# Attention pass of a graph network: the turned maxima come back two groups late, the weighting three, the additions four

**Profiler page.** The page is one execution under the profiler, slowest core; times in us unless marked ns, Lnnn a source line. Parts: engine busy times, 40 slices in busy tenths (PEclk is TensorE's granted clock), DMA queues, the critical chain, the costliest instruction groups (busy, mean ns, idle before and its releaser), DMA issues. The chain is left out here.

```text
span 10354.6 us, 150516 instructions
## 1 busy us (share of the span) xinstructions
PE 5312.5 (51%) x31508; PEld 4556.5 (44%) x31509; DVE 7033.8 (68%) x23201; ACT 3456.5 (33%) x10808; POOL 6854.6 (66%) x6988
## 2 busy tenths in 40 slices
PE   4444444446666666666667444444446444444442
PEld 4444434445555555555555333333334333333331
DVE  4877787776766666666666666666664666666666
ACT  1344334435666666666654111111112000000001
POOL 3777777775555565556642777777773777777773
PEclk8666666667988889888887555555557555555555
DMA  6777877773222222222241222222223222222224
GB/s 158 218 232 230 237 233 230 231 221 91 78 78 78 78 79 78 78 78 78 78 78 40 53 53 53 53 53 53 53 53 43 53 53 53 53 53 53 53 53 49
DMA packets 848530, 1013.74 MB, mean 98 GB/s; under 512 B 389818, under 2 KB 680214, under 8 KB 847865
## 3 DMA queue, kind: packets, MB, share of 16 engines
q0 software_dynamic: 276992, 682.58, 26.2%
q1 hardware_dynamic: 514633, 321.44, 10.5%
q10 hardware_dynamic: 56752, 7.85, 0.5%
HBM read 757.74 MB, written 253.64 MB: 98 GB/s over the span
## 5 line engine op out<-in xcount | busy, mean ns | idle before, releaser
L1621 POOL DMA_INDIRECT c_g<-ltab,c_rec x3520 | 3340.8, 949 | 1156.2 <-issue 993.7
L1654 PE MATMUL c_psA<-c_g,c_hot 128*128 128x128 f32 x7040 | 1823.0, 441 | 2666.5 <-DVE c_hot L1699 2666.5
L1654 PEld LDWEIGHTS c_psA<-c_g,c_hot 128*128 128x128 f32 x7040 | 1567.5, 328 | 2921.6 <-DVE acc L1696 2855.8
L1000 POOL DMA_INDIRECT a_g<-kvtab,a_row x1760 | 1799.6, 1022 | 1219.0 <-ACT a_row L1008 783.3
L539 POOL DMA_INDIRECT acc<-kvtab,ks x1664 | 1670.8, 1004 | 506.8 <-issue 500.4
L1674 DVE SCALAR_TENSOR_TENSOR c_junk<-iota,c_rec,regA 128x128 f32<-128x128 f32 x3520 | 1030.0, 348 | 1055.5 <-DMA c_g<-ltab,c_rec 1054.6
L1629 ACT COPY c_rec<-records 128x8 f32 (+1 forms) x880 | 173.0, 197 | 3970.4 <-DVE c_hot L1699 3959.4
L1696 DVE TENSOR_TENSOR acc<-acc,c_psA 128x128 f32 x3520 | 987.5, 281 | 534.3 <-issue 492.5
L1699 DVE TENSOR_SCALAR c_hot<-iota,c_rec,c_gate 128x128 f32<-128x128 f32 x3520 | 1214.6, 346 | 0.0
L1043 ACT ACTIVATE a_wv<-a_g,a_wv 128x64 f32<-128x64 f32 x3520 | 881.1, 332 | 0.0
L612 PE MATMUL e_psT<-ident,e_rec 128*96 128x128 f32 x1664 | 384.3, 392 | 950.7 <-ACT e_rec L562 936.7
(11 more groups left out here) (226 smaller groups left out, 9142.7 us busy)
## 6 DMA issues: line engine op xcount, KB each, us to landing
kvtab<-acc SPq DMA_DIRECT2D x416, 512.0 KB
c_g<-ltab,c_rec POOLq DMA_INDIRECT x3520
e_rec<-in_edge_attr SPq DMA_DIRECT2D x103, 512.0 KB
a_g<-kvtab,a_row POOLq DMA_INDIRECT x1760
acc<-kvtab,ks POOLq DMA_INDIRECT x1664
ltab<-s_trow SPq DMA_DIRECT2D x28, 451.5 KB
kvtab<-n_kv SPq DMA_DIRECT2D x14, 899.5 KB, 4.7
a_cut<-breaks SPq DMA_DIRECT2D x440, 4.0 KB
```

What stands on the lines that cost most here:

```text
L1000: nc.gpsimd.indirect_dma_start(out=g[r][:, j, :], out_offset=None, in_=kvtab2, in_offset=bass.IndirectOffsetOnAxis(row[r][:, j:j + 1].bitc ...
L1621: nc.gpsimd.indirect_dma_start(out=g[r][:, j, :], out_offset=None, in_=ltab, in_offset=bass.IndirectOffsetOnAxis(rec[r][:, j, 0:1].bitcast ...
L1654: m = nc.tensor.matmul(psA[r][:, j * D:(j + 1) * D], hot[r % 2][:, j, :], g[r][:, j, 0:D], start=True, stop=True)
```

**Starting point.**

| | us |
|---|---|
| median of 3 runs | 10346.58 |
| the profiled execution, its span | 10356.51, 10354.6 |
| first to last gather of the second pass | 2354.9 to 5345.2 |
| one step, 2995 us (first gather to about the end of the last group) over 440 | 6.8 |
| VectorE's waits from 3000 to 5000 us: on ScalarE's reversed scores (L1018) | 248.2 |
| same, on ScalarE's alpha (L1027) | 215.3 |
| same, on TensorE's turned maxima (L1105) | 89.0 |
| same, issue before the products (L1146) | 20.5 |

**Task.**

```python
def _L0_gnn_ref(x, last_update, t, msg, edge_index, ...):
    ...
    q = q_all[dst].reshape(-1, HEADS, CH)
    k = k_all[src].reshape(-1, HEADS, CH) + e      # HEADS = 2, CH = 64
    alpha = jnp.sum(q * k, axis=-1) / math.sqrt(CH)
    m = jax.ops.segment_max(alpha, dst, num_segments=N)
    ex = jnp.exp(alpha - m[dst])
    denom = jax.ops.segment_sum(ex, dst, num_segments=N)
    a = ex / (denom[dst] + 1e-16)
    out_e = (v + e) * a[:, :, None]
    out = jax.ops.segment_sum(out_e.reshape(-1, HEADS * CH), dst, num_segments=N)
    ...
```

**Patch.** Each engine's step order is changed, and the distance between the stages of a group. `turn_back` moves from one step after the scores to two, and stands before `turn_scores` on TensorE; `weights` and `sum_up` move from two to three; `alphas` and the additions from three to four. ScalarE takes `turned_scores` first. VectorE does two additions ahead of the scan and the differences behind it. `take` runs five groups ahead instead of six. No instruction is added or left out, but for one more step at the end.

```diff
-    TOTAL = QUADS + 3
+    TOTAL = QUADS + 4
...
         def body(q, r, k):
-            if live(q - 3):
-                alphas(q - 3, (r - 3) % 8)
+            if live(q - 1):
+                turned_scores(q - 1, (r - 1) % 8)
+            if live(q - 4):
+                alphas(q - 4, (r - 4) % 8)
             if live(q + 2):
                 turned_hot(q + 2, (r + 2) % 8)
-            if live(q - 1):
-                turned_scores(q - 1, (r - 1) % 8)
-            if live(q - 2):
-                weights(q - 2, (r - 2) % 8)
+            if live(q - 3):
+                weights(q - 3, (r - 3) % 8)
             if live(q - 1):
                 turned_maxima(q - 1, (r - 1) % 8)
-            if live(q + 6):
-                take(q + 6, (r + 6) % 8)
+            if live(q + 5):
+                take(q + 5, (r + 5) % 8)
...
         def body(q, r, k):
             if live(q + 1):
                 query(q + 1, (r + 1) % 8)
+            if live(q - 2):
+                turn_back(q - 2, (r - 2) % 8)
             if live(q):
                 turn_scores(q, r)
-            if live(q - 2):
-                sum_up(q - 2, (r - 2) % 8)
-            if live(q - 1):
-                turn_back(q - 1, (r - 1) % 8)
+            if live(q - 3):
+                sum_up(q - 3, (r - 3) % 8)
             if live(q + 3):
                 turn_hot(q + 3, (r + 3) % 8)
...
         def body(q, r, k):
-            p, old = (r - 1) % 8, (r - 3) % 8
-            if live(q - 3):
-                bs = buckets(q - 3)
+            p, old = (r - 1) % 8, (r - 4) % 8
+            if live(q - 4):
+                bs = buckets(q - 4)
             if live(q):
                 products(q, r, k)
                 scores(q, r)
-            if live(q - 3):
-                dve.wait_ge(alpha_ready, q - 2)
-                add(q - 3, old, bs, 0)
+            if live(q - 4):
+                dve.wait_ge(alpha_ready, q - 3)
+                add(q - 4, old, bs, 0)
+                add(q - 4, old, bs, 1)
+            if live(q - 1):
+                maxima(q - 1, p, (q - 1) // 2 if isinstance(q, int) else 4 * k + (r - 1) // 2)
+            if live(q - 4):
+                add(q - 4, old, bs, 2)
             if live(q - 2):
                 differences(q - 2, (r - 2) % 8)
-            if live(q - 3):
-                add(q - 3, old, bs, 1)
+            if live(q - 4):
+                add(q - 4, old, bs, 3)
             if live(q - 2):
                 lesser(q - 2, (r - 2) % 8)
-            if live(q - 3):
-                add(q - 3, old, bs, 2)
-            if live(q - 1):
-                maxima(q - 1, p, (q - 1) // 2 if isinstance(q, int) else 4 * k + (r - 1) // 2)
-            if live(q - 3):
-                add(q - 3, old, bs, 3)
             if live(q + 3):
                 one_hot(q + 3, (r + 3) % 8)
-            if live(q - 3):
-                add(q - 3, old, bs, 4)
+            if live(q - 4):
+                add(q - 4, old, bs, 4)
```

More of the change, by code:

```diff
@@ L1046, in body @@
         def body(q, r, k):
-            if live(q - 3):
-                alphas(q - 3, (r - 3) % 8)
+            if live(q - 1):
+                turned_scores(q - 1, (r - 1) % 8)
+            if live(q - 4):
+                alphas(q - 4, (r - 4) % 8)
             if live(q + 2):
                 turned_hot(q + 2, (r + 2) % 8)
-            if live(q - 1):
-                turned_scores(q - 1, (r - 1) % 8)
-            if live(q - 2):
-                weights(q - 2, (r - 2) % 8)
+            if live(q - 3):
+                weights(q - 3, (r - 3) % 8)
             if live(q - 1):
                 turned_maxima(q - 1, (r - 1) % 8)
-            if live(q + 6):
-                take(q + 6, (r + 6) % 8)
-        for q in range(6):
+            if live(q + 5):
+                take(q + 5, (r + 5) % 8)
+        for q in range(5):
             take(q, q)
```

**Effect.** Run time went down by 7.4%.

The changed kernel takes 9590.21 us, the median of 4 runs (9587.86 to 9592.48), beside 10348.53 us before (4 runs, 10345.83 to 10365.82). The ratio is 0.9264, with a 95% interval of 0.9248 to 0.928: 758 us less. The forecast was 9840 us, with a range from 9700; the direction was right, the gain half as large again as forecast. In the profiled execution, the page of the changed kernel says where it went: only the slices of the second pass (from the tenth to the twentieth of 40) look different, with TensorE at 8 tenths and its granted clock at 9.

A forecast was written before the change was run, and what follows sets the result against it. A ScalarE-TensorE ring bounds the second pass at a mean 6.8 us a step; after the change, 5.6 us with GpSimd binding at full clock. 440 x (6.8 - 5.6) = 530 us, taken as 510, gives 9840 us, range 9700 to 10060.

The forecast's parts named there:

- without the turning back (0.91 us) and the reversal (0.5 us) the ring is left with 5.0 us at full clock: Second pass, ScalarE-TensorE ring: 6.41 us a step less 0.91 and about 0.5 leaves 5.0 us.
- GpSimd's four gathers then bind, at 5.4 us: Second pass: four gathers at 1.023 us with about 0.3 us of issue between set about 5.4 us at full clock.
- at most a fifth of the steps at half clock: Second pass: half-clock share no higher than before, giving 5.4 to 5.8 us a step, likeliest 5.6.
- tighter waits: Second pass: waits a tighter schedule brings lower the saving from 530 us to 510.
- a busier TensorE gets a higher clock: Stages of the profile page show a higher granted clock where TensorE is busier; grounds for expecting at most a fifth half-clock steps.
- The other side: Second pass: denser steps leave TensorE at half clock throughout, 7.5 us a step, 10650 us; chance of slower 0.05.

**Why the prediction was right in direction and too small.**

**What the change did.** Before, ScalarE and TensorE took turns in a ring: weighting, sum, turning back of the maxima, turning of the next one-hots, their copy, reversal of the scores, weighting. One turn was 6.41 us at full clock. The change took the turning back and the reversal out of the ring: the reversal now runs on ScalarE while TensorE sums, the turning back on TensorE while ScalarE weights. One turn is 4.84 us. That is the main cause of the gain. It shows in the runs: with ScalarE's old order alone put back into the changed kernel, the full-clock turn was 5.35 us and the time 9811.69 us instead of 9590.21; with the turning back alone put behind the sum again, the time was 11097.1 us. The last figure holds more than the turning back's own 0.91 us: VectorE's subtraction and its next one-hots came to lie in the ring behind it, and the granted clock fell to 0.61. Longer distances between the stages are what makes the new order possible; with the same distances the time was 9590, 9812 or 11097 us, by where these two pieces stood.

**The gain in three parts.** Three kernels lead from the old to the new. The kernel before with its query products done twice, which only keeps TensorE at full clock, took 10190 us: of the 758 us, some 160 to 170 are the price of the half-clock steps. With ScalarE's reversal moved to the front as well it took 9989 us: some 190 to 200 us are the reversal, 0.45 us a step. From there to the changed kernel, 9590 us, are 398 us. They are the turning back out of the ring, with the new distances and VectorE's new order; these were not tried apart, since the new place needs the distances. At full clock this last part is 5.98 - 4.84 = 1.14 us: 0.91 us for the turning back, and sum to turned one-hots 0.10 and turned one-hots to copy 0.12 us shorter. Of this the mean step got 5.95 - 5.06 = 0.89 us; GpSimd keeps some of it back, below.

**Step of the prediction: without the turning back (0.91 us) and the reversal (0.5 us) the ring is left with 5.0 us at full clock.** Right: 4.84.

**Step: GpSimd's four gathers then bind, at 5.4 us.** This is the step that failed. The mechanism was right, GpSimd runs without a pause in the changed kernel, but the term was too large: its four gathers take 5.05 us. That is the larger part of the miss of 250 us (0.35 us in 440 steps are 154 us). The prediction took the mean gather of before, 1023 ns, for the engine's own time. It was not. From 3000 to 4400 us of the kernel before, 159 of the 820 gathers, one in most of the 205 steps, started 0.1 to 0.3 us after VectorE had begun its one-hots, and these took 1.21 to 1.41 us; of the other 661 all but four took 0.94 to 0.96 us. From 4021 to 4030 us of the kernel before:

```profile
4021.34 0.95 POOL L1000 DMA_INDIRECT a_g<-kvtab,a_row  x1 [0.30 <-issue]
4022.49 0.68 DVE L1139 TENSOR_TENSOR a_hot<-order,iota 128x512 f32<-128x512 f32 x1
4022.59 1.40 POOL L1000 DMA_INDIRECT a_g<-kvtab,a_row  x1 [0.30 <-issue]
...
4027.83 0.95 POOL L1000 DMA_INDIRECT a_g<-kvtab,a_row  x1 [0.30 <-issue]
4028.98 0.68 DVE L1139 TENSOR_TENSOR a_hot<-order,iota 128x512 f32<-128x512 f32 x1
4029.08 1.40 POOL L1000 DMA_INDIRECT a_g<-kvtab,a_row  x1 [0.30 <-issue]
```

Both long gathers end 0.82 us after the end of the one-hots (4023.17 and 4029.66). In the changed kernel GpSimd runs on its own beat and meets the one-hots at changing places. A gather that starts 0.1 to 0.3 us into them is stretched there too (1.18 to 1.45 us from 3600 to 4400 us), but few do, and one that starts before them is not stretched:

```profile
4002.68 0.94 POOL L1000 DMA_INDIRECT a_g<-kvtab,a_row  x1 [0.30 <-issue]
...
4002.88 0.69 DVE L1139 TENSOR_TENSOR a_hot<-order,iota 128x512 f32<-128x512 f32 x1
```

A median beside the mean would have shown it: 946 ns in both kernels. The Trainium skill, page "SBUF — State Buffer", section "Who interferes with whom", says that a VectorE instruction with two SBUF inputs contends with a GpSimd instruction that reads SBUF, and that whichever came first holds the other. The one-hots have two SBUF inputs, and 1.40 us beside 0.95 agrees with it. The other way round it is not borne out here: one-hots that started 0.20 us into a gather (4002.88) took 0.69 us, no longer than alone. No run moved the one-hots alone, so the cause of the stretch rests on these start times.

Nor does GpSimd stand far above the rest. With three gathers of four the changed kernel took 9536.67 us, only 54 us less, 4.96 us a step.

**Step: at most a fifth of the steps at half clock.** The bound held, but 0.2 us was put on the step for it and next to nothing was due: the mean step is 5.06 us and GpSimd's own pace 5.05. The granted clock rose from 0.90 to 0.96, and after a half-clock step the other engines, at 4.84 us, catch up with GpSimd, which has not waited for them. This is the smaller part of the miss, some 80 us; another 20 us was taken off the sum for tighter waits that did not come.

**Step: a busier TensorE gets a higher clock.** Right here, wrong as a rule. The kernel before with the reversal moved alone had TensorE busy 164.78 of 200 us and a granted clock of 0.72; the kernel before, 138.61 us and 0.90. Busy time is itself longer at half clock, so the idle time of a full-clock step is the fairer measure. In the kernel before it is 1.65 + 0.62 us of 6.41:

```profile
4001.29 0.60 PE L1090 MATMUL a_psS<-ident,a_score 128*2 128x128 f32 x4 [1.65 <-DVE a_best L1161]
...
4002.51 1.16 PE L1113 MATMUL a_psA<-a_wv,a_hot 128*128 128x132 f32 x8 [0.62 <-ACT a_wv L1043]
```

With the reversal moved it was 0.84 + 1.00 us of 5.98. The step with the smaller idle share had the lower clock. Had the change only made the reversal move, this step of the argument would have foretold 200 us where nothing came (10356.31 us).

**The other side**, half clock throughout and 10650 us, did not come about in the change. It was no idle threat: the changed kernel with its turning back behind the sum had a granted clock of 0.61.

**What to carry to other kernels.**

When two engines take turns, write down the ring, each hand-over with its start times, and move whatever does not need its neighbour to the other side of the wait; a longer distance between stages is the means for that, and the order within each engine is what decides. A shorter step can be paid back by the clock: one move here cut the full-clock step by 0.43 us and gained nothing. So read the granted clock of the stretch after each move, and before judging the move by its time, try it with extra products that write the same values again and keep the clock up. Take an engine's floor from the median of its undisturbed instructions and the gaps between them, not from a mean that holds a collision of the old schedule.

**What was unexpected of the hardware.**

- Work that changes nothing, 440 more sets of query products, made the kernel 173 us faster: granted clock 0.90 to 1.00, step 6.80 to 6.40 us. The Trainium skill, page "TensorE: Matmul & The Clock Gate", section "A second HAM failure mode: psum-queue depth-cycling", tells of another kernel, in which short idle times between groups of matmuls made the clock go to and fro between its two levels while it cycled through PSUM. The traces agree as to the clock: in the kernel before a sum takes 1.16 us in one step (4002.51) and 2.10 us in the next (4008.92). Whether PSUM plays a part no run here shows.
- The granted clock did not follow TensorE's idle time in a simple way. Full-clock steps with idle times of 1.65 and 0.62 us gave 0.90, with 0.84 and 1.00 us 0.72, and with the products twice and the old order, where 0.76 and 0.62 us were left, 1.00. What in the pattern decides stays open.
- A gather that starts 0.1 to 0.3 us behind the start of VectorE's one-hots ends 0.82 us after them, 1.2 to 1.4 us in all where it otherwise takes 0.95; one that starts 0.2 us ahead of them does not change, and they do not either.
